# Time mixing of a four-block network on one core: x + x1 from PSUM on VectorE, the scatter of a turn one step later, the slots' norm earlier, the last scatter from the normed rows

## The diff under test

It moves work between engines and within each engine's order; what is computed stays. `x01` becomes 2 x_res plus the projected y straight from PSUM on VectorE, two instructions near the end of its step, and the wait for x01 moves from VectorE's `first_sum` to TensorE's `turn_second` (which lets the PSUM bank be written again). Turn r-1 is scattered in the next step instead of its own, ahead of POOL's products; norm1's rstd stands ahead of the products too. TensorE projects r first in a step and turns normed1 of unit 0 behind the values of unit 1. VectorE receives the first product ahead of the second scan. In step 7 the slots' squares, norm and scaling go to the front of the engines' orders, and in step 8 the last turn is scattered from normed3 itself, with slots of its own. ScalarE touches Sigmoid once ahead of the experts.

```diff
+            act.activation(square_junk[:, 0:1], b1_cols[:, 0:1], ACT.Sigmoid)
             act.wait_ge(tables_ready, 1)
...
-                        if follows(r):
+                        if follows(r) and parts != "R":
                             sp.wait_ge(scattered, r * 16 * TURN_TILES)
-                        for u in range(U):
+                        for u in range(U if parts != "R" else 0):
                             sp.dma_start(stage[u][:, :, :], normed3[u][:, :, :]).then_inc(stage_ready[u], 16)
...
                     def turn_second(u):
                         pe.wait_ge(R["normed2_ready"][u], c * NT + NT)
+                        pe.wait_ge(R["x01_ready"][u], c + 2)
                         turn(bank(u, 0), normed2[u], R["turned2"][u])
...
                     if "M" in parts:
+                        time_receptance(0)
                         keys_and_values(0)
-                        time_receptance(0)
...
-                    if "N" in parts:
-                        turn_first(0)
-                    if "C" in parts:
                         receptance(1)
...
                         channel_values(1)
+                    if "N" in parts:
+                        turn_first(0)
...
-                    def scatter(u):
+                    def scatter(r, u):
+                        last = isinstance(r, int) and r == TURNS - 1
+                        rows_now, slots = (normed3, last_slots) if last else (stage, slot_now)
                         settle(pool, slots_ready, r + 1, pool_passed)
-                        settle(pool, stage_ready[u], r * 16 + 32, pool_passed)
+                        if last:
+                            settle(pool, R["normed3_ready"][u], TURNS * NT, pool_passed)
+                        else:
+                            settle(pool, stage_ready[u], r * 16 + 32, pool_passed)
...
-                    if "R" in parts:
-                        scatter(0)
-                    if "M" in parts:
-                        for u in range(U):
-                            pool.wait_ge(R["x1_ready"][u], m + 1)
-                            pool.tensor_tensor(x01[u][:, :, :], x_res[u][:, :, :], x1[u][:, :, :], ALU.add
-                                               ).then_inc(R["x01_ready"][u], 1)
...
-                    if "R" in parts:
-                        scatter(1)
+                    if "R" in parts and "C" in parts and follows(r):
+                        find_places(r - 1)
+                        scatter(r - 1, 0)
...
+                    if "M" in parts:
+                        cross(0)
+                    if "R" in parts and "C" in parts and follows(r):
+                        scatter(r - 1, 1)
+                    if "M" in parts:
+                        cross(1)
...
-                    dve.wait_ge(scattered, 16 * TURN_TILES * (TURNS - 1))
-                    dve.tensor_copy(slot_now[:, :], last_place[:, :]).then_inc(slots_ready, 1)
+                    dve.tensor_copy(last_slots[:, :], last_place[:, :]).then_inc(slots_ready, 1)
...
-                    dve.wait_ge(R["x01_ready"][u], m + 1)
...
+                def sum_with_input(u):
+                    dve.scalar_tensor_tensor(x01[u][:, :, :], x_res[u][:, :, :], 2.0, by_rows(bank(u, 0, 0, T)),
+                                             ALU.mult, ALU.add).then_inc(R["x01_ready"][u], 1)
```

More of the change, by code:

```diff
@@ L745, in step @@
                         turn_third(0)
+                    if "C" in parts:
+                        turn_second(1)
                     if "M" in parts:
@@ L862, in squares @@
                                        ACT.Square).then_inc(R["sq_ready"][u], 1)
+                    if parts == "CR":
+                        act.wait_ge(layer1_w_sem, 16 * 5)
+                        act.wait_ge(rows_in_sem, 48)
+                        for k in range(SC):
+                            act.activation(square_junk[:, :], slot_rows[:, k, :], ACT.Square,
+                                           accum_out=slot_sq[:, k, 0:1]).then_inc(slot_sq_ready, 1)
+                            act.wait_ge(slot_sq_ready, k + 1)
+                    if "M" in parts:
+                        time_gate(0)
                     if "C" in parts:
@@ L894, in step @@
                     if "C" in parts:
-                        channel_gate(0)
+                        squares(1, 1)
+                        channel_gate(1)
                     if "N" in parts:
                         normalise(1, n, 1, x_in_rows, normed1)
-                    if "C" in parts:
-                        squares(1, 1)
-                    if "N" in parts:
                         first_columns(0)
                     if "C" in parts:
[L903 to L911, removed]
                         normalise(3, c, 0, gated, normed3)
+                    if "M" in parts:
+                        normalise(2, m, 0, x1, normed2)
                     if "N" in parts:
@@ L1031, in step @@
                                            ).then_inc(slot_rms_ready, 1)
-                    if "R" in parts:
-                        scatter(1)
+                    if "R" in parts and "C" in parts and follows(r):
+                        find_places(r - 1)
+                        scatter(r - 1, 0)
+                    if "N" in parts:
+                        for u in range(U):
+                            pool.wait_ge(R["var1"][u], n * NT + NT)
+                        norm_scales(p1, both_mean_var[:, :, :, :].rearrange("p u j k -> p (u j) k"),
+                                    both_rstd[:, :, :].rearrange("p u j -> p (u j)"),
+                                    both_shift[:, :, :].rearrange("p u j -> p (u j)"), EPS_TM, U * NT, R["rstd1"][0])
+                    if "M" in parts:
+                        cross(0)
+                    if "R" in parts and "C" in parts and follows(r):
+                        scatter(r - 1, 1)
+                    if "M" in parts:
+                        cross(1)
+                    if "C" in parts:
+                        to_rstd(p3, 3, EPS_LN, c, 0)
+                    if "M" in parts:
+                        for u in range(U):
+                            to_rstd(p2, 2, EPS_TM, m, u)
+                    if parts == "CR":
+                        find_places(r)
+                    if "C" in parts:
+                        to_rstd(p3, 3, EPS_LN, c, 1)
+                    if "R" in parts and "M" not in parts:
+                        for u in range(U):
+                            scatter(r, u)
                 pipeline(pool, step)
```

119 lines of the change are left out of this document (56 added, 63 removed).

## What the kernel has to compute

```python
h = ln(x) * g1 + b1;  h1 = time_shift(h)               # norm1
k, v, r = mix(h, h1, mk) @ Wk, mix(h, h1, mv) @ Wv, mix(h, h1, mr) @ Wr
x1 = x + sigmoid(r) * wkv(k, v, decay, first) @ Wo     # wkv: a recurrence over the rows
h = ln(x1) * g2 + b2;  h1 = time_shift(h)              # norm2
kc = square(relu(mix(h, h1, ck) @ cWk));  rc = sigmoid(mix(h, h1, cr) @ cWr)
x = layernorm(x + x1 + rc * (kc @ cWv))                # norm3
top1 = argmax(softmax(x @ router_w + router_b))        # one of 8 experts per row
x = layernorm(x + expert[top1](x))
x = layernorm(x + linear_attention(x))
x = layernorm(x + soft_moe(x))                         # 8 x 64 slots of learned embeddings
```

## Where the time went without the edit

| what | us |
|---|---|
| median of 3 runs | 707.67 (706.49 to 709.01) |
| the profiled execution | 706.2 |
| its span | 704.5 |
| steps s = 1, the loop s = 2 to 5, s = 6, s = 7 | 21.69, 92.25, 25.23, 22.32 |
| from there to TensorE's first fetched rows (233.57) | 21.72 |

### Its profile

The page is one execution under the profiler, slowest core; times in us unless marked ns, Lnnn a source line. Parts: engine busy times, 40 slices in busy tenths (PEclk is TensorE's granted clock), DMA queues, the critical chain, the costliest instruction groups (busy, mean ns, idle before and its releaser), DMA issues. The chain is left out here.

```text
span 704.5 us, 14982 instructions
## 1 busy us (share of the span) xinstructions
PE 630.2 (89%) x4107; PEld 521.4 (74%) x4108; DVE 471.4 (67%) x1534; ACT 366.8 (52%) x818; POOL 284.2 (40%) x558
## 2 busy tenths in 40 slices
PE   4599989998781799999878899999999999999995
PEld 3488888888671799999734677877777777787773
DVE  5799988988724255445336577777877777777642
ACT  4489877788541344444212455545555455444542
POOL 1444877787555311111144343334443344332201
PEclk9699999999895699999999999999999999999999
DMA  5071112210112677777200000000000000000000
GB/s 146 30 243 60 48 37 67 74 60 16 54 45 88 216 240 228 240 240 234 60 19 9 8 8 9 16 15 15 15 15 15 15 8 11 11 16 8 9 8 15
DMA packets 39458, 46.99 MB, mean 67 GB/s; under 512 B 5184, under 2 KB 31104, under 8 KB 39424
## 3 DMA queue, kind: packets, MB, share of 16 engines
q1 hardware_dynamic: 35520, 39.50, 17.7%
q0 software_dynamic: 3328, 6.82, 3.5%
q10 hardware_dynamic: 576, 0.26, 0.1%
HBM read 34.58 MB, written 7.80 MB: 60 GB/s over the span
## 5 line engine op out<-in xcount | busy, mean ns | idle before, releaser
L449 PE MATMUL banks<-xg_cols,w 128*128 128x128 f32 x624 | 78.7, 281 | 0.3 <-ACT xg_cols L483 0.3
L449 PEld LDWEIGHTS banks<-xg_cols,w 128*128 128x128 f32 x624 | 75.4, 198 | 0.7 <-issue 0.7
L507 DVE SCALAR_TENSOR_TENSOR hidden<-banks,b_cols,gate 128x128 f32<-128x128 f32 x156 | 43.9, 344 | 45.9 <-ACT gate L476 45.9
L476 ACT ACTIVATE gate<-banks,b_cols 128x128 f32<-128x128 f32 x156 | 44.5, 368 | 56.0 <-PE banks L449 56.0
L1507 PE MATMUL banks<-ffn_w,act_cols 128*128 128x128 f32 x512 | 66.2, 278 | 0.7 <-ACT act_cols L1658 0.7
L1507 PEld LDWEIGHTS banks<-ffn_w,act_cols 128*128 128x128 f32 x512 | 60.6, 192 | 7.9 <-issue 6.4
L1501 PE MATMUL banks<-slots_cols,ffn_w 128*128 128x512 f32 x128 | 64.1, 606 | 0.8 <-ACT slots_cols L1673 0.8
L533 POOL DMA_DIRECT2D xg<-sorted_x x40 | 21.9, 546 | 80.8 <-PE banks L458 63.6
L1658 ACT ACTIVATE act_cols<-banks 128x512 f32<-128x512 f32 x64 | 38.2, 597 | 28.2 <-PE banks L1501 28.2
L627 PE MATMUL banks<-consts,normed 128*128 128x128 f32 x96 | 20.6, 301 | 28.2 <-ACT normed L800 28.2
L1724 POOL TENSOR_TENSOR rstd_b<-mean_var_b,eps 128x2 f32<-128x2 f32 x16 | 3.1, 195 | 105.0 <-DVE mean_var_b L1793 105.0
(11 more groups left out here) (244 smaller groups left out, 1622.0 us busy)
## 6 DMA issues: line engine op xcount, KB each, us to landing
w<-w_dram SPq DMA_DIRECT2D x39, 512.0 KB, 4.4
xg<-sorted_x POOLq DMA_DIRECT2D x40, 64.0 KB, 3.8
sorted_y<-y_rows SPq DMA_DIRECT2D x39, 64.0 KB, 3.2
x_in_rows<-x_dram SPq DMA_DIRECT2D x16, 128.0 KB, 2.1
x_res<-x_dram SPq DMA_DIRECT2D x16, 128.0 KB, 2.1
xa<-normed SPq DMA_DIRECT2D x16, 128.0 KB, 2.2
stage<-normed SPq DMA_DIRECT2D x16, 128.0 KB, 2.1
out_dram<-final SPq DMA_DIRECT2D x16, 128.0 KB, 1.8
```

The lines of the kernel that those rows point to most:

```text
L449: last = pe.matmul(bank(u, k, c * P, (c + 1) * P), w1[parity][u][:, lo:lo + P], xg_cols[u][:, :], start=True, stop=True)
L476: act.activation(gate[u][:, c, :], bank(u, 2, c * P, (c + 1) * P), ACT.Sigmoid, bias=b1_cols[:, bass.ds(e1 * GC + XC + c, 1)]).then_inc(ga ...
L507: last = dve.scalar_tensor_tensor(hidden[u][:, c, :], bank(u, 1, c * P, (c + 1) * P), b1_cols[:, bass.ds(e1 * GC + c, 1)], gate[u][:, c, : ...
```

## Timing with the edit

The kernel now needs 1.2% less time.

The changed kernel takes 699.76 us (median of 4 runs, 697.54 to 700.06), the kernel before 707.61 (4 runs). The ratio is 0.9881, 95% interval 0.9855 to 0.9908. Five more rounds gave 699.39 against 707.97, ratio 0.9887 (0.9870 to 0.9904). The profiled execution is the 697.54 one, span 695.9, the fastest of the four. The prediction worked against the profiled 706.2 and came to 697.75, 0.2 from it; the median lies 2.3 above the 697.5 that it states. Two of its terms missed by 1.3 and 1.6, in opposite directions.

The account below looks back on a forecast made before the run. The loop was held by a ring, not one engine. Loop 5.0, start -0.2, last time-mixing step 1.5, next step -1.7 and -0.65, tail 4.5: 8.45 off the profiled 706.2 is 697.75, stated as 697.5 us; range 692.5 to 702.5.

Parts of the forecast that it names:

- the loop: Four looped time-mixing steps: 23.06 us each fall to 21.8, a gain of 5.0 us, ends 2.2 and 7.0.
- the start: First steps: TensorE does the receptance ahead of keys and values at the low clock; -0.2 us, ends 0 and -0.9.
- a ring: Looped step: POOL's queue to the first product, 10.3 us, then VectorE to its step's end, 11.9; 22.2 in all.
- I take 21.8, in the middle: Looped step length, taken between the ring at 22.2 (contended POOL rows) and 21.2 with 1.0 off POOL's part.
- TensorE becomes the bound: Rival: POOL's rows come out undisturbed, the loop runs at 21.3 a step, 2 us more gained, 695.5; chance 0.25.
- x01: Loop: the x+x1 sums leave POOL (1.42 us) and cost VectorE 0.75 for both, ends 0.65 and 0.85.
- L1108's successor: VectorE's sum of both parts of unit 0 in the loop: 0.7 us instead of 2.00, a gain of 1.3.
- the wait ahead of the turn of normed2: Looped step, TensorE: the new wait for the sum is met, the sum being there 0.9 us before it is wanted.
- The stage copy: Looped step: SP's copy waits for the previous turn's scatter, lands at 17.6, wanted at 18.8; hidden with 1.2 us to spare.
- Step 6, step 7 and the tail: Last time-mixing step +1.5 us; step behind it -1.7 and -0.65; tail to the first fetch +4.5, ends 2.6 and 5.0.
- what the squares cost: Step behind the last time mixing: ScalarE's four squares of the slots stand ahead of the columns TensorE waits for; -1.7 us.
- the split: Tail's gain: 2.6 us from VectorE's wait for the slots' norm, the rest of 4.5 from dropping the last stage copy.

Follow-up runs that it names:

- less_tensor: Changed kernel with 8 of the 16 channel receptance matmuls a step left out (the row-before part): loop 85.68 us against 85.65.
- combined kernel: Changed kernel with first product ahead of norm1's rstd, the old start orders, and the slots' squares and norm later: 696.07 us, ratio 0.9828 to the kernel before.
- less_tensor_late: Changed kernel without 8 receptance matmuls a step, first product ahead of norm1's rstd, second DMA pair behind the second product: loop 84.31 us.
- start_order: Changed kernel, steps without channel mixing project k, v of unit 0 before r; first step takes both units' statistics before their spread: loop starts at 74.59, not 73.59.
- start_vector: Changed kernel with old projection and statistics orders at the start, plus VectorE's old order of unit 0's values and state scan: step 0 starts at 31.04 us.

## Afterwards

### Why the prediction was right, point by point

**The total** was right with some luck. Two terms missed against each other: the loop gave 1.6 us more than the 5.0, the start cost 1.34 more than the 0.2. And the sum was taken from a profiled execution 1.5 under the median and then stated for the median; 8.45 off 707.67 would have been 699.2, against 699.76.

**The loop.** The mechanism was the predicted one: a ring through POOL's places, DMAs and product and VectorE's second unit, not TensorE, which less_tensor shows. The size was off at "I take 21.8, in the middle". The ring's POOL part, counted as I did from VectorE's last instruction, is 9.8 (119.28 to 129.04) against 10.3, and VectorE's 11.5 against 11.9; the rows taken under contention were too long, which the text named and then allowed for by half. The loop at 21.4 a step is near the 21.3 of the rival "TensorE becomes the bound", but not for its reason: TensorE's floor of 21.2 and the ring of 21.3 happen to lie side by side, and it took the combined kernel to reach that floor. A better count starts at POOL's last idle time, as in the table above.

**x01.** The two sums cost what was taken (0.41 and 0.40), L1108's successor is at 0.72, the wait ahead of the turn of normed2 is met. The Trainium skill ("SBUF — State Buffer", Who interferes with whom) says that a VectorE instruction with one SBUF input, outside its 2-port modes, doesn't contend with GpSimd, and that one with two contends with a GpSimd instruction that reads SBUF. The trace agrees with both: beside the new sums (117.99 to 119.12) POOL's rstd took its usual 0.19, 0.21 and 0.71, and y, with two SBUF inputs, took 0.95 beside POOL's product, 0.42 without.

**The stage copy** was hidden, with 1.9 us to spare instead of 1.2 (issued at 133.50 behind the second pair, landed at 136.10, and ScalarE's normed3 at 137.96); less_tensor_late moved the second pair, and it became the wait.

**The start** is the step that failed: I priced the receptance and let VectorE's new order in the steps without channel mixing go unread. At the loop the changed kernel is 1.54 late. By the line some 0.45 of it is the clock's moment (12.2 against 11.6, where two runs of the changed kernel differ by 1.8), and 1.1 the change; at step 0, 1.33 late, it is 0.3 and 1.0. VectorE now finishes one unit's statistics before the next one's: the first projection is at 10.05 to 10.26 in the ten runs with that order and at 9.67 to 9.89 in the four without. But start_order and start_vector show that this and the scan's order gain 0.1 at most by themselves. With the first product ahead of norm1's rstd as well, the combined kernel gets 0.5 of the 1.0 back at step 0 (0.2 at the loop), and the rows above put the other 0.5 on the second y behind norm2's statistics. That last part is read, not tried.

**Step 6, step 7 and the tail** came within 0.3 us, though what the squares cost hangs on the clock, 0.5 in one run and 1.7 in another. In the tail the split was wrong, 3.55 and 1.16 instead of 1.9 and 2.6. In the kernel before, the last slots had already stood 0.49 for the scatter of the turn before, so with the copy in place they come sooner only by as much as that scatter does. VectorE's timeline before:

```profile
220.27 0.17 DVE L1182 CAST slot_now<-last_place 128x4 int32<-128x4 f32 x1 [0.49 <-DMA sorted_x<-stage,slot_now]
```

### What to carry to other kernels

Look for the place where a queue last stood idle, and count the ring from there: everything queued between that and the instruction that another engine waits for is on the path, whatever each item's own urgency. Moving two DMAs of that queue behind the wanted instruction was worth 2.3 us a step, taking work off the engine that looked busiest nothing. And when a reordering is judged by its looped step, read the unrolled first and last steps for themselves: the orders that paid in the loop lost some 1.1 us in the first ones.

### What the runs showed of the chip

In the first step the pairs of matmuls of a projection lie 0.85 us apart and then 0.43, while the granted clock column says 1.00 for the whole stretch; the moment of the change lay between 11.6 and 15.5 us in the fourteen profiles of nearly the same instructions. Step 0 starts later by 0.51 us for each us of it and the loop by 0.74, from 73.59 to 76.00 in the ten runs that share a start, not far from the spread of a kernel's runs here (697.54 to 700.06). There the column shows the level: 0.50 as step 0 begins, until 32.7 in the changed kernel and until 36.0 in less_tensor.

Behind TensorE's idle time in step 7 the pairs lie 0.85 us apart as well, and there the column shows it (0.50 from 182.86 to 189, 1.00 from 191 to 195 in the changed kernel, which are the levels of 1.2 and 2.4 GHz); starting TensorE's keys 1.7 us sooner returned 0.5 in one execution and 1.7 in another (combined, 27.39 to 25.73 at the last logits).
